# Attention product on two 64-column array tiles, statistics and turns reordered, and a last image whose borders and shifted k are made without DMA

## The chip, the cores and the metric

One Trainium2 chip, one of its cores. The metric is the time of one execution on the device in microseconds (us). Engines: TensorE (PE; its weight loads are listed apart as PEld), VectorE (DVE), ScalarE (ACT), GpSimd (POOL), and SyncE (SP), which issues the DMAs. All data are float32. In the trace each float32 matrix instruction stands as two MATMUL records with a weight load each (16 instructions of a line are "x32"); a transpose stands as one.

## The reference, cut to what matters

```python
# x: (8, 32, 128, 128)
x = x + L0(gn(x))            # gn: every channel of an image to mean 0, variance 1
x = x + L1(gn(x))
def L0(x):                   # ic = 16, n = h*w//2
    phi1 = softmax(conv1x1(x, w_phi).reshape(b, -1), axis=1).reshape(b, c, n)
    g1 = softmax(conv1x1(x, w_g).reshape(b, -1), axis=1).reshape(b, c, n)
    theta = conv1x1(x, w_theta).reshape(b, c, n)
    att = einsum('bcn,bdn->bcd', g1, phi1)
    return conv1x1(einsum('bcd,bdn->bcn', att, theta).reshape(b, ic, h, w), w_mask)
def L1(x):
    q, k = split(conv(x, w_qk, stride 3, no padding))      # 42 x 42, normalised per image
    attn[i, j] = einsum('bchw,bdhw->bdc', q_pad shifted by (i, j), k)    # 5 x 5 shifts
    ak = conv(attn, weight)                                # 3 x 3 taps, normalised
    kern = weight + ak * temperature                       # a 3x3 kernel for each image
    return relu(conv(x, kern, padding 1))
```

## The kernel before, in words

An image lies on 128 partitions: 2 halves of its rows, by 2 parities of the row, by 32 channels, with 4096 elements each (8 chunks of 512). The program goes in steps; step t does the first stage of image t, the kernel-making of image k = t-1 and the final convolution of image c = t-2, all interleaved by hand, so that nothing but the written order and semaphores sets what runs when. Steps 0 and 1 have no convolution yet (matmuls without use, `idle`, stand in for it), step 8 has only the kernel-making of image 7 and the convolution of image 6, and step 9 only the convolution of image 7.

On TensorE a step runs in this order. `make_logits` (L457, 32x32 tiles) and `turn_logits` (L473, transposes; ScalarE takes their results through the exponential). The strided convolution that makes q and k (`strided_conv`, L486). `attend` (L524): 16 instructions of 128 contracted rows, 128 stationary and 128 moving columns, summed into one 128x128 block of PSUM, of which VectorE keeps the four 32x32 blocks on the diagonal (L867). `turn` (L499): transposes of q and k, which ScalarE copies out as kT (L976), kT_ends (L978) and qT. k is needed at five shifts; SyncE makes four of them by copying kT and kT_ends to other partitions (`shift_k`, L352, eight DMAs). `apply_rounds` (L534) makes x1, the image after the first stage. `correlate` (L509) sums q against the shifted k, `correlate_weight`, `kernel_norms` and `place_kernel` (L448) turn the sums into the image's kernel `conv_w`, which VectorE and ScalarE spread. Between all these stand the 24 units of the convolution of image c (`conv_units`, L405, one unit is two 512-column instructions on two 64-column tiles, L415); `fill(n)` (L570) issues the next n of them, and `fill(CHUNKS*K)` the rest. `finish(n)` on VectorE (L713) empties a finished chunk; a chunk's first unit waits until the chunk two before it has been emptied.

The last part of a step on TensorE is `kernel_norms`, fill(2), `place_kernel`, the mean of x1's means over partitions (`column_mean` at L684), fill(3), the mean of its variances (L688), and the rest of the units. From these VectorE (L722, L729, L834) and GpSimd (L1049) make mean, 1/deviation and `neg_mr`, which is computed in the next step, behind the first `take_logits` (L821). With it ScalarE writes the normalised x1 into both halves of `band` (`normalise_band`, L935 to L942), where the half of each image's rows lies that it has itself; the neighbouring rows are copied in from the other partitions of `band` by six DMAs (`halos`, L326). `strided_conv` of the next step waits for these (L488):

```python
            def strided_conv(b, slot):
                pe.wait_ge(band_halo, per(b, 96, 96))
```

In step 8 VectorE writes one half of the band (L735) and ScalarE the other, and the order is fill 3, 4, 2, 1 and 5, the strided convolution, and then `turn`, fill 2 and so on (L582 to L689), with the same halos and the same `shift_k` by DMA.

Of the kernel before, what the change touches and what calls it, by code (L numbers as in the profile page):

```python
# [33 lines left out]
K = 3  # L34
# [32 lines left out]
CONSTS = (("ident", P), ("blocks", P), ("average", P), ("ones", P), ("fold", HALVES * C), ("qk_of", 2),  # L67
# [21 lines left out]
def build(nc, x, consts, weights, out):  # L89
# [4 lines left out]
    with ExitStack() as ctx:  # L94
# [23 lines left out]
        att_sb = sb("att_sb", [P, P])  # L118
        y1_sb = sb("y1_sb", [P, 64])
# [59 lines left out]
        ps_att = mats[:, 0:P]  # L179
        ps_y1 = mats[:, 0:64]  # L180
# [53 lines left out]
        band_halo = sem("band_halo")  # L234
        qk_bank = sem("qk_bank")
# [74 lines left out]
        def _(sp):  # L310
# [93 lines left out]
        def _(pe):  # L404
            def conv_units(b, slot):  # L405

                for c in range(CHUNKS):
                    for kw in range(K):
                        if c == 0 and kw == 0:
                            pe.wait_ge(conv_w_ready, per(b, 2, 2))  # L410
                            pe.wait_ge(band_halo, per(b, 96, 96))
# [74 lines left out]
            def strided_conv(b, slot):  # L486

                pe.wait_ge(band_halo, per(b, 96, 96))  # L488
# [76 lines left out]
            def step(t, slot, conv=True, kern=True, first=True, ahead=True):  # L565
# [7 lines left out]

                def idle(n):
# [22 lines left out]
                fill(2)  # L597
# [3 lines left out]
                fill(1)  # L601
                if first:
# [39 lines left out]
                if first:  # L642
                    pe.wait_ge(y1_out, per(t, 1, 1))
                    nc.tensor.matmul(ps_z, weight("theta"), y1_sb[:], start=True, stop=True
# [26 lines left out]
                if kern:  # L671
# [4 lines left out]
                    fill(2)  # L676
                    idle(2)
                    place_kernel(k)
# [6 lines left out]
                fill(3)  # L685
                idle(1)
                if first:
# [7 lines left out]
        def _(dve):  # L695
# [112 lines left out]
            def step(t, slot, conv=True, kern=True, first=True, ahead=True):  # L808
# [14 lines left out]

                def x1_stats_bn(chunks):
# [14 lines left out]
                if kern and not first:  # L839
                    normalise_band(k, 1 - slot)  # L840
# [87 lines left out]
        def _(act):  # L928
# [140 lines left out]
def constants():  # L1069
# [4 lines left out]
    made["blocks"][:] = p[:, None] // C == p[None] // C  # L1074
# [66 lines left out]
```

## Time and profile before

| | us |
|---|---|
| median of 3 runs (516.24 to 517.93) | 516.62 |
| the profiled execution, its own time | 517.91 |
| its span in the profile | 516.0 |
| TensorE busy in the span (93%) | 480.9 |
| VectorE, ScalarE, GpSimd busy | 246.1, 198.8, 25.1 |

Busy time and span belong to the one profiled execution; 1.9 us of its time lie outside the span. The granted clock of TensorE was 0.99 over the span (1.00 is the higher of its two levels, 2.4 GHz). A busy TensorE does not tell that every record was needed so long: matmuls overlap, and the start of the next record is the better mark. In the rows below a start is counted from the span's start.

### The profile page before, as it was taken

The numbers are of one execution on the slowest core, as the hardware profiler recorded it, in microseconds if no ns is written. First come the engines' busy times: TensorE is split into PE (matmuls) and PEld (weight loads), VectorE is DVE, ScalarE is ACT, GpSimd is POOL, SyncE is SP. The second block draws the span as 40 slices with busy tenths as digits, with TensorE's granted clock in tenths as the row PEclk, the third lists the DMA queues.
The fourth block names the chain that finished last, engine by engine and source line by source line (L and its number), as shares of the span: only waits on it lengthen the run. The fifth ranks groups of instructions, "written<-read, shape, count | busy, mean of one in ns | idle before, by whom it ended". The sixth has DMA issues, their size and how long they took to land.

```text
span 516.0 us, 8368 instructions
## 1 busy us (share of the span) xinstructions
PE 480.9 (93%) x3404; PEld 231.2 (45%) x3404; DVE 246.1 (48%) x674; ACT 198.8 (39%) x401; POOL 25.1 (5%) x37
## 2 busy tenths in 40 slices
PE   5997999999999999999999999999999999977895
PEld 2372464524563455333653455345533365323542
DVE  6748443465167616564466516761655026510222
ACT  1043545355342724373435434272437343303100
POOL 1000001000010001000100001000100000000000
PEclk9999899999999999999999999999999999989999
DMA  8802751277139714784348713981416430754144
GB/s 233 187 0 63 146 119 55 55 164 168 29 86 241 166 45 112 155 193 103 97 102 201 164 37 81 240 174 33 114 42 143 102 93 22 163 123 112 43 97 108
DMA packets 52727, 59.50 MB, mean 115 GB/s; under 512 B 5889, under 2 KB 43217, under 8 KB 51665
## 3 DMA queue, kind: packets, MB, share of 16 engines
q1 hardware_dynamic: 52688, 58.97, 48.9%
q8 instruction: 27, 0.44, 0.3%
q14 instruction: 12, 0.09, 0.1%
HBM read 17.98 MB, written 16.78 MB: 67 GB/s over the span
## 4 chain that ended last, share of the span: by engine, by line
PE 59%; ACT 12%; DVE 9%; DMA 8%; SPq 6%; issue 4%; POOL 1%; POOLq 0%; ACTq 0%; DVEq 0%
PE conv_ps L415 16%; PE wide L493 11%; ACT band L941 7%; DMA band<-band 7%; PE mats L513 5%; PE mats L529 5%; PE wide L546 5%; SPq L340 3%; PE wide L467 3%; PE conv_ps L578 3%; ACT raw L1006 3%; DVE bn L828 3%; SPq L362 2%; PE conv_ps L430 2%; PE wide L482 2%
## 5 line engine op out<-in xcount | busy, mean ns | idle before, releaser
L415 PE MATMUL conv_ps<-band,conv_w 128*64 128x512 f32 x768 | 182.1, 602 | 1.9 <-DVE x L713 1.9
L415 PEld LDWEIGHTS conv_ps<-band,conv_w 128*64 128x64 f32 x768 | 49.3, 135 | 81.1 <-issue 71.6
L941 ACT ACTIVATE band<-x,neg_mr,rstd 64x4096 f32<-64x4096 f32 x15 | 57.1, 3805 | 42.9 <-DVE neg_mr L834 42.7
L493 PE MATMUL wide<-band,weight_sb 128*64 128x462 f32 (+1 forms) x192 | 59.2, 773 | 6.1 <-DMA band<-band 5.1
L713 DVE SCALAR_TENSOR_TENSOR x<-conv_ps,x 128x512 f32<-128x512 f32 x64 | 43.8, 685 | 44.3 <-PE conv_ps L415 44.0
L1006 ACT ACTIVATE raw<-wide,neg_max 128x512 f32<-128x512 f32 x64 | 43.1, 686 | 48.6 <-PE wide L482 48.6
L1023 ACT ACTIVATE x<-wide,mean_x 128x512 f32<-128x512 f32 x64 | 39.5, 686 | 57.9 <-PE wide L546 57.8
L828 DVE BATCH_NORM_STATS2 bn<-x 128x6 f32<-128x512 f32 x64 | 40.1, 681 | 34.0 <-ACT x L1023 34.0
L821 DVE TENSOR_SCALAR_CACHE_REDUCE raw<-wide 128x512 f32<-128x512 f32 x64 | 40.9, 687 | 11.1 <-PE wide L467 11.0
L863 DVE COPY sums<-cols 128x2 f32<-128x2 f32 x8 | 1.3, 159 | 82.2 <-PE cols L624 82.2
L740 DVE BATCH_NORM_STATS2 bn<-xin 128x6 f32<-128x512 f32 x64 | 38.9, 679 | 3.0 <-DMA xin<-x 3.0
L513 PE MATMUL mats<-kT,qT 128*128 128x160 f32 x224 | 34.2, 312 | 2.9 <-DMA kT<-kT_ends 2.8
L493 PEld LDWEIGHTS wide<-band,weight_sb 128*64 128x64 f32 x192 | 15.7, 147 | 46.7 <-issue 34.5
L513 PEld LDWEIGHTS mats<-kT,qT 128*128 128x128 f32 x224 | 32.3, 198 | 8.9 <-DMA kT<-kT_ends 6.5
L963 ACT COPY qk<-wide 128x168 f32<-128x168 f32 (+1 forms) x48 | 10.5, 292 | 64.8 <-PE wide L493 64.8
L482 PE MATMUL wide<-const_sb,raw 128*128 128x128 f32 x256 | 34.5, 278 | 0.5 <-ACT raw L1006 0.5
L546 PE MATMUL wide<-xin,apply_w 64*32 64x512 f32 x512 | 33.0, 598 | 0.6 <-ACT x L1023 0.6
L482 PEld LDWEIGHTS wide<-const_sb,raw 128*128 128x128 f32 x256 | 27.8, 141 | 12.9 <-ACT raw L1006 7.3
L529 PEld LDWEIGHTS mats<-raw 128*128 128x128 f32 x256 | 29.5, 192 | 8.3 <-issue 7.5
L578 PE MATMUL conv_ps<-const_sb 128*128 128x512 f32 x64 | 32.5, 626 | 0.0
L529 PE MATMUL mats<-raw 128*128 128x128 f32 x256 | 31.0, 278 | 0.5 <-ACT raw L1006 0.5
L757 DVE TENSOR_SCALAR xin<-xin,mean_x,rstd 128x1024 f32<-128x1024 f32 x32 | 24.8, 809 | 0.3
(95 smaller groups left out, 355.3 us busy)
## 6 DMA issues: line engine op xcount, KB each, us to landing
out<-x SPq DMA_DIRECT2D x128, 128.0 KB, 2.4
band<-band SPq DMA_DIRECT2D x32, 503.8 KB, 6.1
xin<-x SPq DMA_DIRECT2D x28, 512.0 KB, 8.6
kT<-kT SPq DMA_DIRECT2D x16, 196.0 KB
kT<-kT_ends SPq DMA_DIRECT2D x16, 196.0 KB
xin<-x SPq DMA_DIRECT2D x8, 192.0 KB, 4.5
weight_sb<-weights SPq DMA_DIRECT2D x1, 816.5 KB, 8.3
xin<-x SPq DMA_DIRECT2D x4, 128.0 KB, 5.4
```

Source lines behind the costliest of these rows:

```text
L415: mm = nc.tensor.matmul(conv_ps[64 * h:64 * h + 64, c % CONV_BANKS, :], conv_w[slot][:, h, kw, :], band[slot][h][:, PPC * c:PPC * (c + 1), ...
L482: mm = nc.tensor.transpose(wide[:, 2 * (i % 2) + m, g * P:(g + 1) * P], raw[:, s, 2 * m + h, g * P:(g + 1) * P], ident)
L493: mm = nc.tensor.matmul(wide[64 * h:64 * h + 64, u, 0:n * Q2], w_qk[:, 2 * h + u, kw, :], band[slot][h][:, g0:g0 + 3 * (n - 1) + 1:3, 1 + ...
L513: nc.tensor.matmul(ps_corr, qT[:, h, hl:hl + 4, :], kT[:, :, h, hl, :], start=(n == 0), stop=(n == len(CORR_STEPS) - 1))
L529: mm = nc.tensor.matmul(ps_att, logits[:, r, 1, 4 * i:4 * i + 4, :], logits[:, r, 0, 4 * i:4 * i + 4, :], start=(r == 0 and i == 0), stop= ...
L546: mm = nc.tensor.matmul(wide[p0:p0 + C, 2 * (m % 2) + s, :], apply_w[64 * s:64 * s + 64, C * h:C * (h + 1)], rows[64 * s:64 * s + 64, 2 * ...
L578: nc.tensor.matmul(conv_ps[:, 0, :], ident, const_sb[:, 0:BANK], start=True, stop=True)
L713: V.scalar_tensor_tensor(y, conv_ps[:, c % CONV_BANKS, :].rearrange("p (g w) -> p g w", w=W), 0.0, y, ALU.max, ALU.add).then_inc(y_out, 1)
L821: V.tensor_scalar(raw[:, (n % 4) // 2, 2 * (n // 4) + n % 2, :], wide[:, n % 4, :], 0.0, None, ALU.add, ALU.max, accum_out=mx[:, n:n + 1]) ...
L828: ins = V.bn_stats(bn[1][:, n, :], x1[t % 3][:, PPC * n:PPC * (n + 1), :])
L941: A.activation(band[slot][h][own_rows, :, 1:1 + W], x1[b % 3][own_rows], ACT.Identity, bias=neg_mr[own_rows], scale=rstd[1][own_rows]).the ...
L1006: A.activation(logits[:, r, i, :, IC * h:IC * (h + 1)], turned_in[:, i], ACT.Exp, bias=neg_max[:, i:i + 1], accum_out=part[:, i, n:n + 1]) ...
```

## The change

1. `attend` gives each 64 of the 128 rows of the block to its own 64-column tile: 32 instructions with 64 stationary and 64 moving columns in place of 16 with 128 and 128. What fell outside the two 64x64 blocks on the diagonal is no longer computed (it was masked away). The block mask, att_sb and y1_sb become half as large, and the product that makes y1 has 64 columns, the one that makes z 64 contracted rows.
2. `turn_logits` 2 and 3 stand together behind fill(3), instead of fill(2), turn 2, fill(1), turn 3.
3. At the end of a step: `kernel_norms`, fill(1), the mean of means, fill(2), `place_kernel`, the mean of variances at once, and then the rest. VectorE takes the mean straight after the kernel is made, and computes `neg_mr` in the same step ahead of finish(7). ScalarE's `normalise_band` now waits by itself until the convolution that reads the same band buffer is done.
4. In step 8 five of the six halo copies are made by VectorE and ScalarE straight from x1, one stays a DMA; k is shifted by four TensorE products with a shifted identity (`move_k`, 448 columns each), which VectorE copies out; and the order is a new one. The constants get two columns of zeros on each side of the identity for this.

Core of the diff (memory shapes, semaphores' declarations and constants are left out):

```diff
@@ SyncE, step
-                if kern:
-                    halos(k, 1 - slot, (0, 1) if first else (1, 0))
+                if kern and first:
+                    halos(k, 1 - slot, (0, 1))
+                elif kern:
+                    sp.wait_ge(band_own[0], per(k, 1, 1))
+                    sp.dma_start(band[1 - slot][0][96:128, 0:PAIRS - 1], band[1 - slot][0][0:32, 1:PAIRS]
+                                 ).then_inc(band_halo, 16)
...
                 if kern:
                     q_halos(k)
+                if kern and first:
                     shift_k(k)
@@ TensorE
+            def move_k(j, bank):
+                src = kT[:, HALO] if j in (1, 3) else kT_ends[:, int(j > HALO)]
+                a = CONST_AT["ident"][0] + HALO - j
+                nc.tensor.matmul(wide[0:QP, bank, 0:2 * QB * C], const_sb[0:QP, a:a + QP],
+                                 src.rearrange("p h n c -> p (h n c)"), start=True, stop=True).then_inc(k_moved, 1)
...
                     for i in range(8):
-                        mm = nc.tensor.matmul(
-                            ps_att, logits[:, r, 1, 4 * i:4 * i + 4, :], logits[:, r, 0, 4 * i:4 * i + 4, :],
-                            start=(r == 0 and i == 0), stop=(r == 1 and i == 7))
+                        for u in range(2):
+                            pairs = slice(4 * i + 2 * u, 4 * i + 2 * u + 2)
+                            mm = nc.tensor.matmul(
+                                ps_att[64 * u:64 * u + 64, :], logits[:, r, 1, pairs, :], logits[:, r, 0, pairs, :],
+                                start=(r == 0 and i == 0), stop=(r == 1 and i == 7))
...
+                if kern and not first:
+                    fill(10)
+                    pe.wait_ge(x1_out, per(k, CHUNKS, CHUNKS))
+                    strided_conv(k, 1 - slot)
+                    fill(1)
+                    pe.wait_ge(qk_out, per(k, 2, 2))
+                    turn(k, (0, 1), range(QB))
+                    fill(1)
+                    pe.wait_ge(k_turned, per(k, 2, 1))
+                    move_k(1, 3)
+                    fill(2)
+                    pe.wait_ge(turned_out, per(k, 2, 1))
+                    move_k(3, 0)
+                    pe.wait_ge(k_turned, per(k, 2, 2))
+                    move_k(0, 1)
+                    pe.wait_ge(k_moved_out, 1)
+                    move_k(4, 3)
+                    fill(1)
...
+                    turn(k, (2,), (-2, -1, QB, QB + 1))
+                    fill(1)
...
+                    pe.wait_ge(k_moved_out, 4)
+                    correlate()
+                    correlate_last()
+                    fill(1)
+                    correlate_weight(k)
+                    fill(1)
+                    kernel_norms(k)
+                    fill(3)
+                    place_kernel(k)
+                    fill(CHUNKS * K)
+                    return
...
-                fill(2)
+                fill(3)
                 idle(2)
                 if first:
                     turn_logits(t, 2)
-                fill(1)
-                if first:
                     turn_logits(t, 3)
...
-                    fill(2)
-                    idle(2)
-                    place_kernel(k)
+                    fill(1)
...
                     column_mean(own[1][:, 0:1], ps_mean, y_own, t, y_mean)
-                fill(3)
+                fill(2)
                 idle(1)
+                if kern:
+                    place_kernel(k)
                 if first:
                     column_mean(spread[1][:], ps_var, y_spread, t, y_var)
@@ VectorE, last image
+                    normalise_band(k, 1 - slot)
+                    finish(0)
+                    copy_rows(bd[1][0:32, 1:PAIRS, 1:1 + W], xs[96:128, 0:PAIRS - 1], 96)
+                    finish(1)
+                    copy_rows(bd[1][32:64, 0:PAIRS - 1, 1:1 + W], xs[64:96, 1:PAIRS], 64)
+                    copy_rows(bd[0][96:128, PAIRS - 1:PAIRS, 1:1 + W], xs[64:96, 0:1], 64
+                              ).then_inc(band_copied[1], 1)
+                    finish(2)
+                    finish(3)
+                    moved(1, 1)
...
@@ VectorE, step
-                if kern:
-                    dve.wait_ge(y_rstd, per(k, 1, 1))
-                    V.scalar_tensor_tensor(neg_mr[:], mean[1][:], -1.0, rstd[1][:], ALU.mult, ALU.mult
-                                           ).then_inc(y_neg, 1)
...
                 if first:
+                    mean_offset(1, t, y_link, y_mean, mean[1], y_spread)
                     finish(5)
                 if kern:
                     spread_kernel(k, 1 - slot)
                 if first:
-                    mean_offset(1, t, y_link, y_mean, mean[1], y_spread)
+                    variance(1, t, y_var, y_vareps)
                 finish(6)
                 if first:
-                    variance(1, t, y_var, y_vareps)
+                    dve.wait_ge(y_rstd, per(t, 1, 1))
+                    V.scalar_tensor_tensor(neg_mr[:], mean[1][:], -1.0, rstd[1][:], ALU.mult, ALU.mult
+                                           ).then_inc(y_neg, 1)
                 finish(7)
@@ ScalarE
                 act.wait_ge(y_neg, per(b, 1, 1))
+                if b >= 2:
+                    act.wait_ge(conv_bank, per(b - 2, CHUNKS, CHUNKS))
...
+                if kern and not first:
+                    for dst, rows in ((band[1 - slot][0][64:96, 1:PAIRS, 1:1 + W], x1[k % 3][32:64, 0:PAIRS - 1]),
+                                      (band[1 - slot][1][0:32, 0:1, 1:1 + W], x1[k % 3][32:64, PAIRS - 1:PAIRS])):
+                        ins = A.activation(dst, rows, ACT.Identity, bias=neg_mr[32:64], scale=rstd[1][32:64])
+                    ins.then_inc(band_copied[0], 1)
```

What the change moves. First TensorE in the middle of step 3 (lines of the kernel before: L482 turn_logits, L415 units, L493 strided convolution, L529 attend, L503 turn), before:

```order
L482 MATMUL wide<-const_sb,raw 128x128 x8
L415 MATMUL conv_ps<-band,conv_w 64x512 x2
L482 MATMUL wide<-const_sb,raw 128x128 x8
L415 MATMUL conv_ps<-band,conv_w 64x512 x4
L493 MATMUL wide<-band,weight_sb 64x462 x6
L493 MATMUL wide<-band,weight_sb 64x420 x6
L529 MATMUL mats<-raw 128x128 x16
```

and now (L507, L440, L518 and L556 are the same operations):

```order
L440 MATMUL conv_ps<-band,conv_w 64x512 x6
L507 MATMUL wide<-const_sb,raw 128x128 x16
L440 MATMUL conv_ps<-band,conv_w 64x512 x4
L518 MATMUL wide<-band,weight_sb 64x462 x6
L518 MATMUL wide<-band,weight_sb 64x420 x6
L556 MATMUL mats<-raw 64x64 x32
```

The unit between the two turns has moved ahead of them, and attend has twice the instructions on half the columns and half the rows of the result.

Then VectorE at the end of step 3 (L713 finishes, L781 spreads the kernel, L724 to L726 mean and offset, L731 variance, L821 take_logits of step 4, L834 neg_mr), before:

```order
L772 SCALAR_TENSOR_TENSOR kern_sb<-mats,kfac,weight_sb 96x128 x3
L713 SCALAR_TENSOR_TENSOR x_0<-conv_ps,x_0 128x512
L781 COPY conv_w<-mats 32x192
...
L724 COPY mean<-cols 128x1
L725 TENSOR_TENSOR offs<-own,mean 128x1
L726 SCALAR_TENSOR_TENSOR spread<-offs,own 128x1
L713 SCALAR_TENSOR_TENSOR x_0<-conv_ps,x_0 128x512
L731 TENSOR_SCALAR vareps<-cols 128x1
L713 SCALAR_TENSOR_TENSOR x_0<-conv_ps,x_0 128x512
L821 TENSOR_SCALAR raw,mx<-wide 128x512
L834 SCALAR_TENSOR_TENSOR neg_mr<-mean,rstd 128x1
```

and now:

```order
L835 SCALAR_TENSOR_TENSOR kern_sb<-mats,kfac,weight_sb 96x128 x3
L787 COPY mean<-cols 128x1
L788 TENSOR_TENSOR offs<-own,mean 128x1
L789 SCALAR_TENSOR_TENSOR spread<-offs,own 128x1
L776 SCALAR_TENSOR_TENSOR x_0<-conv_ps,x_0 128x512
L844 COPY conv_w<-mats 32x192
...
L794 TENSOR_SCALAR vareps<-cols 128x1
L776 SCALAR_TENSOR_TENSOR x_0<-conv_ps,x_0 128x512
L1024 SCALAR_TENSOR_TENSOR neg_mr<-mean,rstd 128x1
L776 SCALAR_TENSOR_TENSOR x_0<-conv_ps,x_0 128x512
L884 TENSOR_SCALAR raw,mx<-wide 128x512 x4
```

The mean has moved ahead of the spreading of the kernel, and neg_mr from behind the first take_logits of the next step to a place ahead of the last finish of this one.

Last, TensorE in step 8 (L518 strided convolution, L528 turn, L427 move_k, L440 units, L538 correlate) as it is now; before, the sixteen units of L415 x32, one of them still step 7's, stood ahead of the strided convolution, and no row of 448 columns was there:

```order
L440 MATMUL conv_ps<-band,conv_w 64x512 x26
L518 MATMUL wide<-band,weight_sb 64x462 x6
L518 MATMUL wide<-band,weight_sb 64x420 x6
L440 MATMUL conv_ps<-band,conv_w 64x512 x2
L528 MATMUL wide<-const_sb,qk 128x128 x7
L440 MATMUL conv_ps<-band,conv_w 64x512 x2
L427 MATMUL wide<-kT,const_sb 128x448
L440 MATMUL conv_ps<-band,conv_w 64x512 x4
L427 MATMUL wide<-kT,const_sb 128x448
L427 MATMUL wide<-kT_ends,const_sb 128x448 x2
L440 MATMUL conv_ps<-band,conv_w 64x512 x2
L528 MATMUL wide<-const_sb,qk 128x128 x4
```

Ten units of step 8 (with three of step 7, x26) stand ahead of the strided convolution now; the other units fill the places between it and the correlation.

## Rows read from the trace of the kernel before

**Rows 1.** Windows, strided convolution to strided convolution (length, busy by engine, clock, DMA share, GB/s)

```profile
126.27:181.68 55.41, 54.40 (x416) 26.28 (x416) 29.25 (x81) 24.57 (x51) 3.05 (x4) 1.00 0.55 129
237.14:293.33 56.19, 54.40 (x417) 26.30 (x417) 30.49 (x85) 25.83 (x53) 3.04 (x4) 1.00 0.57 132
```

**Rows 2.** Waits of PE, whole span: us in total, times, longest

```profile
PE wide L493 <- DMA band<-band: 5.1, 6, 2.7
PE mats L513 <- DMA kT<-kT_ends: 2.8, 2, 2.3
```

**Rows 3.** Timeline of PE, attend and what follows it: start, length, idle before

```profile
188.94 3.84 PE L529 MATMUL mats<-raw 128*128 128x128 f32 x32
192.61 0.93 PE L503 MATMUL wide<-const_sb,qk 128*128 128x128 f32 x7
```

**Rows 4.** Timeline of PE's weight loads, attend and two units

```profile
188.93 3.65 PEld L529 LDWEIGHTS mats<-raw 128*128 128x128 f32 x32 [1.09 <-issue]
...
193.58 0.20 PEld L415 LDWEIGHTS conv_ps<-band,conv_w 128*64 128x64 f32 x4
194.07 0.14 PEld L415 LDWEIGHTS conv_ps<-band,conv_w 128*64 128x64 f32 x2 [0.29 <-issue]
```

**Rows 5.** Timeline of PE: tiled products at other widths

```profile
207.01 1.28 PE L519 MATMUL mats<-kT,qT 128*32 128x160 f32 x28
...
490.05 20.82 PE L415 MATMUL conv_ps<-band,conv_w 128*64 128x512 f32 x96 [1.95 <-DVE x L713]
```

**Rows 6.** Timeline of PE: one unit and one turn between others

```profile
177.47 1.08 PE L415 MATMUL conv_ps<-band,conv_w 128*64 128x512 f32 x4
178.48 1.10 PE L482 MATMUL wide<-const_sb,raw 128*128 128x128 f32 x8
```

**Rows 7.** Timeline of PE at a step's end

```profile
211.43 0.33 PE L445 MATMUL cols<-ksq,const_sb 96*96 96x1 f32 x2
...
214.47 0.47 PE L453 MATMUL mats<-const_sb,kern_sb 96*128 96x96 f32 x3 [0.84 <-DVE kern_sb L772]
...
219.06 1.14 PE L467 MATMUL wide<-xin,weight_sb 32*32 32x512 f32 x32
```

**Rows 8.** Timeline of DVE at the same step's end

```profile
212.56 0.14 DVE L762 TENSOR_SCALAR knrm<-cols 96x1 f32<-96x1 f32 x1
...
213.55 0.86 DVE L772 SCALAR_TENSOR_TENSOR kern_sb<-mats,kfac,weight_sb 96x128 f32<-96x128 f32 x3
```

**Rows 9.** Timeline of ACT: both halves of the band

```profile
221.20 7.63 ACT L941 ACTIVATE band<-x,neg_mr,rstd 64x4096 f32<-64x4096 f32 x2 [5.33 <-DVE neg_mr L834]
```

**Rows 10.** Windows around it: the last two figures are DMA share and GB/s

```profile
221.00:223.00 2.00, 2.00 (x15) 0.58 (x14) 1.97 (x10) 1.80 (x1) 0.00 (x0) 1.00 1.13 331
223.00:225.00 2.00, 2.00 (x38) 0.59 (x34) 1.44 (x4) 2.00 (x1) 0.00 (x0) 1.00 0.14 41
```

**Rows 11.** Timeline of PE at the end of step 1

```profile
107.27 0.38 PE L425 MATMUL cols<-spread,const_sb 128*128 128x1 f32 x2 [0.66 <-DVE spread L726]
```

**Rows 12.** Timeline of PE in step 8

```profile
441.10 13.96 PE L415 MATMUL conv_ps<-band,conv_w 128*64 128x512 f32 x64
457.77 7.97 PE L493 MATMUL wide<-band,weight_sb 128*64 128x462 f32 x24 [2.72 <-DMA band<-band]
466.48 0.98 PE L503 MATMUL wide<-const_sb,qk 128*128 128x128 f32 x7 [0.73 <-ACT qk L963]
...
475.29 5.71 PE L513 MATMUL mats<-kT,qT 128*128 128x160 f32 x28 [2.33 <-DMA kT<-kT_ends]
```

**Rows 13.** Window of the strided convolution of step 8 (columns as in rows 1, clock before the DMA share)

```profile
457.77:466.48 8.71, 7.97 (x25) 2.09 (x25) 0.00 (x0) 1.33 (x7) 0.00 (x0) 0.80 0.14 35
```

**Rows 14.** Timeline of DVE in step 8

```profile
443.02 2.42 DVE L735 TENSOR_SCALAR band<-x,mean,rstd 64x4096 f32<-64x4096 f32 x1
```

**Rows 15.** The page: a group (busy, mean ns) and a DMA (KB, us to landing)

```profile
L713 DVE SCALAR_TENSOR_TENSOR x<-conv_ps,x 128x512 f32<-128x512 f32 x64 | 43.8, 685 | 44.3 <-PE conv_ps L415 44.0
...
band<-band SPq DMA_DIRECT2D x32, 503.8 KB, 6.1
```

More of the change, by code:

```diff
@@ L64 @@
 RUNS = (((0, QH // 2 + 1, 1), (2, QH // 2, 0)), ((0, QH // 2 + 1, 0), (1, QH // 2, 1)))
-CONSTS = (("ident", P), ("blocks", P), ("average", P), ("ones", P), ("fold", HALVES * C), ("qk_of", 2),
+CONSTS = (("left", 2), ("ident", P), ("right", 2), ("blocks", 64), ("average", P), ("ones", P), ("fold", HALVES * C), ("qk_of", 2),
           ("same_out", K * C),
@@ L117, in build @@
         kT_ends = sb("kT_ends", [QP, 2, HALVES, QB, C])
-        att_sb = sb("att_sb", [P, P])
-        y1_sb = sb("y1_sb", [P, 64])
+        att_sb = sb("att_sb", [P, 64])
+        y1_sb = sb("y1_sb", [64, 64])
         apply_w = sb("apply_w", [P, HALVES * C])
@@ L178, in build @@
         conv_ps = ps("conv_ps", [P, CONV_BANKS, BANK])
-        ps_att = mats[:, 0:P]
-        ps_y1 = mats[:, 0:64]
+        ps_att = mats[:, 0:64]
+        ps_y1 = mats[0:64, 0:64]
         ps_z = mats[:, 64:128]
@@ L234, in build @@
         band_halo = sem("band_halo")
+        band_copied = [sem(f"band_copied{h}") for h in range(HALVES)]
+        k_moved = sem("k_moved")
+        k_moved_out = sem("k_moved_out")
         qk_bank = sem("qk_bank")
@@ L404, in _, with await_band @@
         def _(pe):
+            def await_band(b):
+                if b < B - 1:
+                    pe.wait_ge(band_halo, per(b, 96, 96))
+                else:
+                    pe.wait_ge(band_halo, per(b, 96, 16))
+                    for h in range(HALVES):
+                        pe.wait_ge(band_own[h], per(b, 1, 1))
+                        pe.wait_ge(band_copied[h], 1)
+            def move_k(j, bank):
[3 more added lines that the diff above has]
+                                 src.rearrange("p h n c -> p (h n c)"), start=True, stop=True).then_inc(k_moved, 1)
             def conv_units(b, slot):
@@ L410, in conv_units @@
                             pe.wait_ge(conv_w_ready, per(b, 2, 2))
-                            pe.wait_ge(band_halo, per(b, 96, 96))
+                            await_band(b)
                         if kw == 0:
@@ L486, in strided_conv @@
             def strided_conv(b, slot):
-                pe.wait_ge(band_halo, per(b, 96, 96))
+                await_band(b)
                 for u in range(2):
@@ L572, in fill @@
                         next(units, None)
+                if kern and not first:
[16 more added lines that the diff above has]
+                    fill(1)
+                    pe.wait_ge(q_halo, per(k, 32, 32))
+                    pe.wait_ge(q_dup, per(k, 2, 2))
+                    turn(k, (2,), (-2, -1, QB, QB + 1))
+                    fill(1)
+                    pe.wait_ge(qk_sq2, per(k, 1, 1))
+                    nc.tensor.matmul(ps_nrm, const("ones"), sq2[:], start=True, stop=True
+                                     ).then_inc(nrm_done, 1)
+                    pe.wait_ge(turned_out, per(k, 2, 2))
+                    pe.wait_ge(k_moved_out, 4)
[9 more added lines that the diff above has]
+                    return
                 def idle(n):
@@ L643, in step @@
                     pe.wait_ge(y1_out, per(t, 1, 1))
-                    nc.tensor.matmul(ps_z, weight("theta"), y1_sb[:], start=True, stop=True
+                    nc.tensor.matmul(ps_z, weight("theta", 64), y1_sb[:], start=True, stop=True
                                      ).then_inc(z_done, 1)
@@ L822, in take_logits, with last_image, moved, copy_rows @@
                                         ALU.add, ALU.max, accum_out=mx[:, n:n + 1]).then_inc(logit_out, 1)
+                def last_image(finish):
+                    def moved(n, j):
+                        dve.wait_ge(k_moved, n)
+                        V.tensor_copy(kT[:, j].rearrange("p h n c -> p (h n c)"),
+                                      wide[0:QP, (3, 0, 1, 3)[n - 1], 0:2 * QB * C]).then_inc(k_moved_out, 1)
+                    bd, xs = band[1 - slot], x1[k % 3]
+                    def copy_rows(dst, src, p0):
+                        return V.tensor_scalar(dst, src, mean[1][p0:p0 + C], rstd[1][p0:p0 + C],
+                                               ALU.subtract, ALU.mult)
+                    normalise_band(k, 1 - slot)
[8 more added lines that the diff above has]
+                    moved(1, 1)
+                    moved(2, 3)
+                    moved(3, 0)
+                    moved(4, 4)
+                    finish(4)
+                    dve.wait_ge(qk_sq, per(k, 1, 1))
+                    V.tensor_scalar(sq2[:], const("qk_of"), sq[:], None, ALU.mult).then_inc(qk_sq2, 1)
+                    dve.wait_ge(nrm_done, per(k, 1, 1))
+                    V.tensor_scalar(nrm[:], ps_nrm, EPS_L2 * EPS_L2, None, ALU.max).then_inc(nrm_max, 1)
+                    dve.wait_ge(nrm_inv, per(k, 1, 1))
+                    V.tensor_tensor(qk_scale[:], inv_nrm[:, 0:1], inv_nrm[:, 1:2], ALU.mult
+                                    ).then_inc(qk_scaled, 1)
+                    finish(5)
+                    kernel_norm(k)
+                    make_kernel(k)
+                    finish(6)
+                    spread_kernel(k, 1 - slot)
+                    finish(7)
                 def x1_stats_bn(chunks):
@@ L839, in step @@
                 if kern and not first:
-                    normalise_band(k, 1 - slot)
+                    last_image(finish)
+                    return
                 finish(0)
```

2 lines of the change are left out of this document (1 added, 1 removed).

## The prediction

> **What bounds the kernel now.** I read the windows from one strided convolution to the next first: TensorE is busy 54.40 of 55.41 to 56.19 us [rows 1], so a middle step is TensorE's own work plus little waiting. The list of TensorE's waits and the timeline of a step's end then show which waiting: 0.84 us for the kernel ahead of `place_kernel` [rows 7], and what is left of a window, 0.2 to 0.95 us, ahead of the strided convolution, mostly for the halo DMAs [rows 1, 2]. Step 8 is different: TensorE waits 2.72 us for the halos, 0.73 for q and k, 2.33 for the shifted k [rows 12] and 1.95 before the last convolution [rows 5]. So work taken from TensorE in a step counts in full as long as the band is there in time, and in step 8 it is the waits that are for sale.
>
> **Attend.** Before, it runs from 188.94 to 192.61, 3.67 us for 32 records, 0.115 each [rows 3]. The weight loads of these records cover the same stretch (3.65 us, [rows 4]), so loading and streaming 128 columns go on side by side, and neither alone is the bound. Now there are 64 records, but 64 columns are loaded and 64 streamed, on two tiles. That two 64-column tiles stream side by side shows in the last convolution: 96 records of 512 columns in 20.82 us, 0.434 for a pair, where 512 columns at 0.115 for 128 would be 0.46 for one [rows 5]. That two tiles load side by side shows in four loads of 64 columns taking 0.20 us where two take 0.14: 0.06 for a further pair [rows 4]. So a pair should cost half of 0.115, 0.0575, and 32 pairs 1.84 us; with the 0.14 of a change of tile size (below) 1.98. I take a gain of 1.7. The other end is no gain, 3.67, should load and stream of such small tiles not overlap. In steps 2 to 7 attend lies on TensorE's path with no wait behind it that would keep the gain: `turn` needs q and k from ScalarE, but the shifted k, the den chain and y1 all start from records behind attend and move along with it. In steps 0 and 1 half of attend runs ahead of the last exponentials and only the other half counts, 0.9. Sum: 6 x 1.7 + 2 x 0.9 = 12.0 us less.
>
> A rule speaks against this. The trace has 3.67, so here measurement and rule differ, and I follow the measurement.
>
> **y1 and z.** The product for z has now 64 contracted rows between two of 128, which may add up to two changes of tile size; none would be 0. I take 0.15 in seven steps, 1.0 more.
>
> **Turns together.** A unit set between two turns takes 1.01 us from start to start [rows 6], against 0.867 in an unbroken run (20.82 over 24 units, [rows 5]): 0.14 for a change of tile size. Two changes go: 0.29 a step. The second turn needs the first exponentials of ScalarE; they are at work while the now three units run, so it waits for nothing. Counted where TensorE is the bound, five steps: 1.45 less.
>
> **The end of a step.** From `kernel_norms` (211.43) to the next `make_logits` (219.06) are 7.63 us [rows 7]. On VectorE the statistics end about when L762 starts (212.56) and the kernel is ready at 213.55 + 0.86 = 214.41 [rows 8]. Now: kernel_norms to 211.7, one unit (1.01) to 212.7, mean of means at 212.8 for 0.3, since L762 must end first; two units (1.87) to 215.0, when the kernel has been there for half a microsecond; place and the mean of variances 0.6 to 215.6, three units to 218.35. The wait of 0.84 is filled, and a new one of about 0.1 comes. VectorE empties chunk 5 behind the mean now, at 215.6, just when the last three units want it; should it be later, each tenth counts. Gain 0.7 in six steps: 4.4 us less.
>
> **The band.** ScalarE starts the band 2.14 us after `make_logits` starts (219.06 to 221.20) and needs 7.63 for both halves [rows 7, 9], and the next strided convolution starts at 237.14 [rows 1]: 18.1 us after `make_logits`, nearly all of it TensorE's own path. Now neg_mr is ready about a microsecond before the last unit ends, and the band starts as the units end, some 2 us earlier. TensorE's path gets only 0.29 shorter there. So the waits ahead of the strided convolution go: 5.1 less the 2.7 of step 8 [rows 2], plus the 0.95 in the second window that the list has elsewhere, 3.3 us less. What is queued behind the new wait of ScalarE for the convolution is the band itself, then the exponentials, which have not started by then; VectorE's wait for 1/deviation holds up finish(7), which has to wait for the last unit anyway.
>
> **The end of step 1.** There the mean of variances waits 0.66 us for VectorE [rows 11], behind the spreading of the kernel, and two idle matmuls ahead of `place_kernel` go. Between 0.66 and the 2 us by which the band starts earlier I take 1.2 less.
>
> **Step 8.** Its units start at 441.10 + 1.0 = 442.1 [rows 12]. Now ten units end 8.8 us later. VectorE needs 0.7 to finish step 7, 2.42 for its half [rows 14], and then two copies of 31/32 of that length, 2.35 each, a short one of 0.2 and two finishes of 0.69 [rows 15]: 9.4 us. ScalarE needs 3.8 for its half and as much for a copy, 7.9. The one DMA starts at 4.0 and landed in 6.1 with others beside it [rows 15]; alone I put it at 5. So the strided convolution starts at about 9.45, a wait of 0.65 in place of 2.72. The shifts by TensorE cost 4 x 448 columns, at 0.115 for 128 and two records each 0.8 apiece, 3.2 us, and some 0.4 for more changes of tile size. They remove the 2.33, and units standing between remove the 0.73 and the 1.95. Also the strided convolution took 7.97 instead of 7.26 (181.68 to 188.94, [rows 1, 3]) and the correlation 5.71 instead of 28 x 160 columns at 0.115 for 128, 4.0: behind its wait the first was granted a mean clock of 0.80 [rows 13], so part of it ran at the lower of the two levels, and shorter waits should leave both at the upper. Sum: 2.07 + 2.33 + 0.73 + 1.95 + 0.7 + 1.7 - 3.6 = 5.9 us less. VectorE's four copies of shifted k lie beside units and finishes that are not due yet.
>
> **Sum.** -12.0 + 1.0 - 1.45 - 4.4 - 3.3 - 1.2 - 5.9 = -27.25 us. The profiled execution took 517.91, so 490.7 on its scale; it lay 1.3 above the median of the runs shown, so against 516.62 I forecast 489.4 us.
>
> **Rivals.** (1) Attend gains nothing, because load and stream of small tiles come one behind the other, 0.06 + 0.06 a pair: 32 x 0.115 is 3.7 again, and the time 489.4 + 12.0 = 501.4. For it: no row has tiles with so little to stream. Against it: [rows 4]. That is the rule of the page above.
>
> (2) A record has a least cost. The densest long run of records on tiles is L519, 28 in 1.28 us [rows 5], 0.046 each; at that price attend is 64 x 0.046 = 2.9 us, the gain less than half of mine, and the time 489.4 + 7 x 0.95 = 496. Against it: these records stream 160 columns, four at a time, which alone fills 0.036 each. The Trainium skill, "TensorEngine Tiling (Array Packing)", section "Instruction Overhead", points this way: it says each matmul carries some 60 cycles and advises against tiling a dimension that is already small.
>
> (3) The halos keep the strided convolution waiting. The DMA engines are full until 223 (share 1.13), then nearly idle (0.14) until the halos come [rows 10]. Halos 2 to 3 us earlier meet loads and stores still under way; if the band is ready no sooner than before, 18.1 to 18.7 us after `make_logits`, TensorE waits 0.4 to 1.1 more than I have in six steps: 492 to 496.
>
> (4) Slower. If the two tiles do not run side by side and a 64-column record costs what a 128-column one does, attend takes 64 x 0.115 = 7.4 us, 3.7 more in six steps and 1.8 in two: 25.8 us, against 15.25 gained elsewhere, about 527. It decides from an attend of about 5.9 us on, 0.09 a record. Against it: 0.217 a record in the last convolution [rows 5].
>
> (5) Step 8 gains little, because VectorE's copies to other partitions run at half the speed of the row I took: 4.7 more, 494.
>
> **How the numbers follow.** My forecast 0.66, (1) 0.07, (2) 0.10, (3) 0.10, (4) 0.02, (5) 0.05. The range reaches down to 484.5 (attend at 1.7 us, no cost for z, no wait in step 8) and up to 499, which holds (2), (3) and (5) and leaves (1) and (4) out. About 0.3% is what a measurement here can tell from no change. Faster by more 0.97, within 0.01, slower by more 0.02.
>
> **What would show it.** In the profile of the changed kernel: attend with 64 records from start to the turn in 1.9 to 2.1 us (2.9 for rival 2, 3.7 for 1); windows between strided convolutions of 52.5 to 53, with no wait ahead of them; `place_kernel` without a wait; ScalarE's band starting with `make_logits`, not 2 us behind; in step 8 the strided convolution some 9.5 us behind its first unit, and no wait ahead of the correlation. I am wrong if the windows stay above 54, or if the time from the first unit of step 8 to the end is above 70 us (before 73.9, by my sum 68).

## The result and the profile after

| | before | changed |
|---|---|---|
| median of 4 runs each (lowest to highest), us | 517.27 (516.24 to 518.23) | 494.22 (492.63 to 495.53) |
| profiled execution, its own time and span, us | 517.91, 516.0 | 493.74, 491.6 |

The ratio is 0.9555, with a 95% interval of 0.9525 to 0.9584. The profiled execution lost 24.2 us, against 27.25 in the sum.

The windows of the profile after, from one strided convolution to the next (length, busy time of PE, PEld, DVE, ACT and POOL, granted clock, DMA share, GB/s), and last the strided convolution of step 8 alone:

```profile
121.45:173.80 52.35, 52.32 (x450) 24.98 (x450) 29.77 (x83) 25.09 (x51) 3.04 (x4) 1.00 0.61 145
226.17:278.53 52.36, 52.32 (x450) 24.66 (x447) 29.82 (x83) 25.09 (x51) 3.04 (x4) 1.00 0.60 139
432.31:440.44 8.13, 8.13 (x26) 2.85 (x28) 0.58 (x1) 0.67 (x3) 0.00 (x0) 0.75 0.01 2
```

Beside [rows 1] these windows are 3.1 and 3.8 us shorter, and no more than 0.04 us is left in them in which TensorE is not busy. The last of the five middle windows (330.90 to 383.99) takes 53.09, with a wait of 0.65 us for the shifted k in it. TensorE's timeline of step 3 shows where that comes from:

```profile
128.59 2.05 PE L556 MATMUL mats<-raw 128*64 128x64 f32 x64
130.57 0.99 PE L528 MATMUL wide<-const_sb,qk 128*128 128x128 f32 x7
...
149.67 0.33 PE L470 MATMUL cols<-ksq,const_sb 96*96 96x1 f32 x2
...
150.96 0.36 PE L450 MATMUL cols<-own,const_sb 128*128 128x1 f32 x2
...
153.12 0.47 PE L478 MATMUL mats<-const_sb,kern_sb 96*128 96x96 f32 x3
...
156.48 1.14 PE L492 MATMUL wide<-xin,weight_sb 32*32 32x512 f32 x32
```

Attend lasts from 128.59 to 130.57, 1.98 us against 3.67 [rows 3]. The step's end, from 149.67 to 156.48, lasts 6.81 against 7.63 [rows 7], and `place_kernel` (L478) carries no wait. ScalarE begins the band 0.2 us behind `make_logits`, once the units have ended, where it was 2.14 behind [rows 7, 9]:

```profile
156.69 7.64 ACT L1047 ACTIVATE band<-x,neg_mr,rstd 64x4096 f32<-64x4096 f32 x2 [2.16 <-PE conv_ps L440]
```

The list of TensorE's waits over the whole span (total, times, longest) no longer names a DMA of the band. From it, two waits of step 8 that were not there before (L518 and the units, L440), the wait of attend's second half for the exponentials of steps 0 and 1, which keeps half of its gain there as the prediction had it, and the one wait for the shifted k that is left, in step 6 [rows 2]:

```profile
PE wide L518 <- DVE band L897: 3.8, 1, 3.8
...
PE mats L556 <- ACT raw L1117: 1.9, 2, 0.9
PE conv_ps L440 <- DVE x L776: 1.4, 1, 1.4
PE mats L538 <- DMA kT<-kT_ends: 0.7, 1, 0.7
```

TensorE in step 8 (first and last of these rows reach into its neighbours: three units of step 7 stand in the first, and the correlation ends the stretch):

```profile
415.54 10.52 PE L440 MATMUL conv_ps<-band,conv_w 128*64 128x512 f32 x48
427.44 1.08 PE L440 MATMUL conv_ps<-band,conv_w 128*64 128x512 f32 x4 [1.38 <-DVE x L776]
432.31 8.13 PE L518 MATMUL wide<-band,weight_sb 128*64 128x462 f32 x24 [3.80 <-DVE band L897]
...
451.28 4.05 PE L538 MATMUL mats<-kT,qT 128*128 128x160 f32 x28
```

And VectorE, which it waits for:

```profile
419.11 2.42 DVE L798 TENSOR_SCALAR band<-x,mean,rstd 64x4096 f32<-64x4096 f32 x1
421.55 0.69 DVE L776 SCALAR_TENSOR_TENSOR x<-conv_ps,x 128x512 f32<-128x512 f32 x1
422.28 4.40 DVE L897 TENSOR_SCALAR band<-x,mean,rstd 32x3968 f32<-32x3968 f32 x1
...
427.42 4.75 DVE L897 TENSOR_SCALAR band<-x,mean,rstd 32x3968 f32<-32x3968 f32 x2
```

The half band is 4096 elements a partition in 2.42 us, 0.59 ns each. The first copy is 3968 elements in 4.40 us, 1.11 ns each, nearly twice that; the second takes 4.40 as well, and the row shows 4.75 with the short third one, 0.34, behind it. The chunk that is emptied between the two (finish(1), L776) is emptied late for the same reason, and a unit waits 1.38 us for it. The strided convolution then waits 3.80 us and is granted a clock of 0.75 (the window above): 7.94 us from its start to that of the next record, 440.25.

The whole difference can be laid out by starts:

| stretch of the program | before | changed | difference |
|---|---|---|---|
| start to strided convolution of step 2 | 126.27 | 121.45 | -4.8 |
| from there to that of step 7 (five windows) | 278.8 | 262.5 | -16.3 |
| from there to the first unit of step 8 | 37.0 | 34.3 | -2.7 |
| from there to the end of the span | 73.9 | 73.3 | -0.6 |

(The first unit of step 8 is at 415.54 plus three units at 0.867 and one change of tile size of 0.14, 418.28.) So 23.8 us were gained up to step 8, where the sum had 21.35, and step 8 gave 0.6 where the sum had 5.9.

### The profile page after: what moved, and what is told of

Read it like the earlier page. It is cut to its first block, busy times and chain, and to the rows that moved or that the text cites. A ratio compares the mean times of both kernels' runs of the same rounds, so it can differ in the third digit from the quotient of the medians.

```text
span 491.6 us, 8889 instructions
## 1 busy us (share of the span) xinstructions
PE 465.9 (95%) x3664; PEld 216.2 (44%) x3664; DVE 257.4 (52%) x681; ACT 202.8 (41%) x403; POOL 25.1 (5%) x37
## 4 chain that ended last, share of the span: by engine, by line
PE 85%; DVE 6%; ACT 3%; SPq 2%; DMA 2%; issue 1%; POOL 0%; ACTq 0%; POOLq 0%
PE conv_ps L440 33%; PE wide L518 12%; PE mats L538 6%; PE wide L507 6%; PE wide L573 5%; PE conv_ps L643 4%; PE wide L492 4%; PE mats L556 3%; PE wide L528 2%; ACT raw L1117 2%; PE mats L544 2%; DVE band L897 2%; PE cols L450 2%; DVE bn L932 1%; DMA xin<-x 1%; PE mats L462 1%
## 5 line engine op out<-in xcount | busy, mean ns | idle before, releaser
L440 PE MATMUL conv_ps<-band,conv_w 128*64 128x512 f32 x768 | 181.5, 602 | 1.6 <-DVE x L776 1.4
L440 PEld LDWEIGHTS conv_ps<-band,conv_w 128*64 128x64 f32 x768 | 48.3, 135 | 85.5 <-issue 74.7
L776 DVE SCALAR_TENSOR_TENSOR x<-conv_ps,x 128x512 f32<-128x512 f32 x64 | 43.9, 686 | 57.7 <-PE conv_ps L440 57.1
L518 PE MATMUL wide<-band,weight_sb 128*64 128x462 f32 (+1 forms) x192 | 59.2, 773 | 3.8 <-DVE band L897 3.8
L518 PEld LDWEIGHTS wide<-band,weight_sb 128*64 128x64 f32 x192 | 15.0, 148 | 44.0 <-issue 40.3
L507 PE MATMUL wide<-const_sb,raw 128*128 128x128 f32 x256 | 33.2, 276 | 0.5 <-ACT raw L1117 0.5
L538 PEld LDWEIGHTS mats<-kT,qT 128*128 128x128 f32 x224 | 30.7, 190 | 6.2 <-issue 3.6
L538 PE MATMUL mats<-kT,qT 128*128 128x160 f32 x224 | 32.4, 302 | 0.7 <-DMA kT<-kT_ends 0.7
L1069 ACT COPY qk<-wide 128x168 f32<-128x168 f32 (+1 forms) x48 | 10.5, 292 | 54.4 <-PE wide L518 54.4
L507 PEld LDWEIGHTS wide<-const_sb,raw 128*128 128x128 f32 x256 | 27.9, 140 | 8.1 <-ACT raw L1117 7.2
L1160 POOL TENSOR_TENSOR rstd<-vareps,half_power 128x1 f32<-128x1 f32 x16 | 8.8, 549 | 269.3 <-DVE vareps L794 269.3
L492 PE MATMUL wide<-xin,weight_sb 32*32 32x512 f32 x512 | 20.9, 628 | 1.0 <-DVE xin L820 1.0
```

Of the source, the lines that this page charges most:

```text
L440: mm = nc.tensor.matmul(conv_ps[64 * h:64 * h + 64, c % CONV_BANKS, :], conv_w[slot][:, h, kw, :], band[slot][h][:, PPC * c:PPC * (c + 1), ...
L492: mm = nc.tensor.matmul(wide[C * j:C * (j + 1), q, :], weight("logit")[C * q:C * (q + 1), :], xin[slot][C * q:C * (q + 1), n, :], start=Tr ...
L507: mm = nc.tensor.transpose(wide[:, 2 * (i % 2) + m, g * P:(g + 1) * P], raw[:, s, 2 * m + h, g * P:(g + 1) * P], ident)
L518: mm = nc.tensor.matmul(wide[64 * h:64 * h + 64, u, 0:n * Q2], w_qk[:, 2 * h + u, kw, :], band[slot][h][:, g0:g0 + 3 * (n - 1) + 1:3, 1 + ...
L538: nc.tensor.matmul(ps_corr, qT[:, h, hl:hl + 4, :], kT[:, :, h, hl, :], start=(n == 0), stop=(n == len(CORR_STEPS) - 1))
L776: V.scalar_tensor_tensor(y, conv_ps[:, c % CONV_BANKS, :].rearrange("p (g w) -> p g w", w=W), 0.0, y, ALU.max, ALU.add).then_inc(y_out, 1)
```

## The experiments

Two theories stood for the slow copies. A: the form of the access decides; the copy writes 31 separate rows (the band's rows have margins) from a source whose 31 rows are one unbroken run. B: the partitions decide; it reads 32 partitions and writes 32 others.

**30 rows and 1 row.** The changed kernel, with

```
-  copy_rows(bd[1][0:32, 1:PAIRS, 1:1 + W], xs[96:128, 0:PAIRS - 1], 96)
+  copy_rows(bd[1][0:32, 1:PAIRS - 1, 1:1 + W], xs[96:128, 0:PAIRS - 2], 96)
+  copy_rows(bd[1][0:32, PAIRS - 1:PAIRS, 1:1 + W], xs[96:128, PAIRS - 2:PAIRS - 1], 96)
```

and the second copy cut in the same way.

> The changed kernel with VectorE's two long copies of step 8 cut into 30 rows and 1 row each; nothing else. Theory A (an odd number of destination rows makes such a copy run at half speed): the 30-row pieces take 30/32 of 2.42 = 2.27 us instead of 4.40, the single rows some 0.34, as the short copy does now; the strided convolution of step 8 starts about 3.7 us earlier against its first unit, its wait falls from 3.80 to some 1.5 us and it takes 7.3 instead of 7.9 us: about 489.8 us. Theory B (the copy is slow because it goes to other partitions, or has 32 of them): the pieces take 30/31 of 4.40 = 4.26 us, plus 0.34 for each single row, and the time is 494 to 495 us, no better than the changed kernel.

488.41 us, ratio 0.9462 (0.9422 to 0.9501). VectorE's two copies and the strided convolution:

```profile
421.37 2.54 DVE L897 TENSOR_SCALAR band<-x,mean,rstd 32x3840 f32<-32x3840 f32 x2
...
424.65 2.88 DVE L897 TENSOR_SCALAR band<-x,mean,rstd 32x3840 f32<-32x3840 f32 x3
```
```profile
427.68 7.33 PE L518 MATMUL wide<-band,weight_sb 128*64 128x462 f32 x24 [1.67 <-DVE band L897]
```

The same data to the same partitions now take 2.54 us in place of 4.40. The wait for the chunk is gone, the other fell from 3.80 to 1.67, and the strided convolution takes 7.13 us to the next record (434.81) where it took 7.94, at a granted clock of 1.00. B falls.

**126 and 2 columns.** All 31 rows again, but 126 columns and then 2, so that the source is broken into 31 rows as the destination is (the first copy is shown; the second is cut in the same way):

```
+  copy_rows(bd[1][0:32, 1:PAIRS, 1:W - 1], xs[96:128, 0:PAIRS - 1, 0:W - 2], 96)
+  copy_rows(bd[1][0:32, 1:PAIRS, W - 1:1 + W], xs[96:128, 0:PAIRS - 1, W - 2:W], 96)
```

> The changed kernel with the same two copies kept at 31 rows but cut into columns 0 to 125 and 126 to 127, so that neither side is one unbroken run any more and source and destination both have 31 rows. Theory A in the form that the Trainium skill gives it (VectorE: DVE Perf Modes: outermost counts both even, or equal): the long pieces take 31 x 126 elements at 0.59 ns = 2.3 us and the time is as in the kernel with 30 rows and 1, about 490. Theory A in the plain form (any odd count is slow): 31 x 126 at 1.11 ns = 4.3 us, and 494 to 495. Theory B: 4.3 us and 494 to 495 as well.

489.05 us in its one run. VectorE:

```profile
422.31 2.62 DVE L897 TENSOR_SCALAR band<-x,mean,rstd 32x3906 f32<-32x3906 f32 x2
```

So 31 rows alone do not make it slow; 31 rows written from one unbroken run do.

**The own half in 31 rows.** The run with 30 and 1 rows, with the half band on VectorE's own partitions, until now one instruction of 32 rows, in two:

```
+  for g0, g1 in ((0, PAIRS - 1), (PAIRS - 1, PAIRS)):
+      ins = V.tensor_scalar(band[slot][1][64:128, g0:g1, 1:1 + W], x1[b % 3][64:128, g0:g1], ...
```

> The run with 30 and 1 rows, with one edit more: the half band that VectorE makes on its own 64 partitions, which was one instruction of 32 rows at 2.42 us, is cut into 31 rows and 1 row. Theory (the number of rows sets the speed): the 31-row instruction takes 4.3 to 4.4 us although it crosses no partitions, both long copies start 2 to 2.2 us later, and the time is 490 to 491 us. Rival (the crossing of partitions sets it): it takes 2.35 us and the time stays at 488.4 to 488.7 us.

491.47 us, ratio 0.9502 (0.9456 to 0.9548). From the first unit of step 8 (417.86) to the end (488.9) are 71.0 us, against 68.8 in the run with 30 and 1 rows. VectorE's half band, and the first copy behind it:

```profile
418.69 4.67 DVE L799 TENSOR_SCALAR band<-x,mean,rstd 64x3968 f32<-64x3968 f32 x2
...
424.11 2.54 DVE L899 TENSOR_SCALAR band<-x,mean,rstd 32x3840 f32<-32x3840 f32 x2
```

The slow form now appears on 64 partitions that are not crossed, and the fast one on the crossing: A is shown from both sides.

**Eleven units.** The run with 30 and 1 rows, with fill(11) in place of fill(10) ahead of the strided convolution of step 8.

> The run with 30 and 1 rows, with eleven units of the last but one convolution ahead of the strided convolution of step 8 in place of ten. Theory: a unit of some 0.9 us is taken out of the 1.67 us that the strided convolution still waited for VectorE's copies, and nothing later gets longer, so the wait falls to 0.8 us and the time to 487.5 us. Rival: the unit is missed later as cover for a wait, and the time stays at 488.4 us.

488.36 us, ratio 0.9436 (0.9394 to 0.9479). The strided convolution:

```profile
428.56 7.33 PE L518 MATMUL wide<-band,weight_sb 128*64 128x462 f32 x24 [0.81 <-DVE band L897]
```

Its wait fell by 0.86, and from the first unit of step 8 (418.24) to the end (486.2) are 68.0 us, again against 68.8 (417.37 to 486.2). The medians cannot tell 0.9 us apart. Both versions beat the changed kernel by 5 to 6 us, worked out from the ratios, and this one has the lowest ratio of all that were run.

**Attend alone.** The kernel before with part 1 of the change (the loop of attend, the half block mask, att_sb, y1_sb and the product for z), and nothing else.

> The kernel before with the change of attend alone (two 64-column tiles, smaller mask, y1 and z); order and step 8 as before. By the working of the prediction: attend 1.98 instead of 3.67 us in six steps and half of that gain in two, 12 us less, and 0.15 to 0.3 us a step given back at z: 506 to 507 us against 517.3. Rival: in the order of before the gain is partly lost, because the band or the shifted k comes too late once attend is short; then the waits ahead of the strided convolution or of the correlation grow by up to 1.7 us a step, and the time lies between 508 and 516.

503.75 us, ratio 0.9764 (0.9714 to 0.9813), 13.1 us less. Attend there:

```profile
129.65 2.05 PE L531 MATMUL mats<-raw 128*64 128x64 f32 x64
131.64 0.98 PE L503 MATMUL wide<-const_sb,qk 128*128 128x128 f32 x7
```

1.99 us again. By its starts the five middle windows took 271.6 us, 7.25 less than before: 1.45 a step, which is the 1.69 of attend less 0.24 for what it costs elsewhere. Six steps at that price and two at the 0.9 of the prediction give 10.5. The profiled execution also had 56.0 us from the strided convolution of step 8 (444.84) to the end of its span (500.8), where before has 58.2, with the same waits in it: 2.2 us that are the clock's and not attend's, since here the strided convolution and the correlation of step 8 were both granted 1.00, and before 0.80 over the first [rows 13] and 0.70 over the second. Together that is 12.7, which is why the time lies below the 506 to 507 us that were expected.

**Order alone.** The kernel before with the turns together and the new step end; attend and step 8 as they were.

> The kernel before with the reordered step end and the turns put together, but attend and step 8 as before. Theory by the terms of the sum: turns 1.45, step end 4.4, band waits 3.3, end of step 1 1.2, in all 10 to 11 us less: 506 us. By the run with the changed attend alone (13.1 us less) and the run with step 8 as before (491.0) the reorder should be worth 517 - 13 - 491 = 13 us: 504 us. Rival: the two parts are not additive, because the reorder needs the time that a shorter attend leaves; then it is 509 us or more.

505.31 us, ratio 0.9771 (0.9716 to 0.9825), 12.6 less. The product of this ratio and that of attend alone is 0.954; the run that has both (next) has 0.9501, with an interval that holds 0.954. The middle windows took 270.5 us, 8.35 less. The two parts together give 15.6 of the 16.3 in the table: they add up.

**Step 8 as before**, all the rest of the change in place.

> The changed kernel with step 8 put back as it was (six halo DMAs, shifted k by DMA, the old order), the other parts kept. Theory now: the new step 8 is worth only about half a microsecond, since from its first unit to the end of the span the changed kernel needs 73.3 us against 73.9 before: 494 to 495.5 us, not to be told from the changed kernel. Rival, the prediction's own term: 5.9 us, 500 us.

491.0 us, ratio 0.9501 (0.946 to 0.9543), below the 494 to 495.5 us that were expected: the new step 8 as written is worth nothing, perhaps less than nothing (the changed kernel's interval is 0.9525 to 0.9584). Its six runs lie apart, four at 490.5 to 491.5 and two at 494.4. The profiled one was of the latter; beside the order alone, which has the same step 8, it shows why. Windows of the strided convolution, of the stretch up to the last convolution, and of the last convolution, first here and then in the order alone:

```profile
432.74:440.71 7.97, 7.97 (x24) 2.03 (x24) 0.00 (x0) 0.67 (x3) 0.00 (x0) 0.79 0.16 39
440.71:465.05 24.34, 19.21 (x123) 11.66 (x123) 4.18 (x15) 6.51 (x21) 1.24 (x2) 0.93 0.30 82
465.05:488.00 22.95, 22.41 (x96) 7.76 (x96) 5.79 (x9) 0.00 (x0) 0.00 (x0) 0.93 0.38 92
```
```profile
446.41:453.74 7.33, 7.33 (x24) 1.68 (x24) 0.00 (x0) 0.67 (x3) 0.00 (x0) 1.00 0.17 42
453.74:476.39 22.65, 17.53 (x122) 9.98 (x123) 4.19 (x15) 6.51 (x21) 1.24 (x2) 1.00 0.33 88
476.39:498.00 21.61, 20.82 (x96) 8.11 (x96) 5.99 (x9) 0.00 (x0) 0.00 (x0) 1.00 0.40 98
```

The same records, behind waits of the same length (2.60 and 2.64 us ahead of the strided convolution), took 0.64, 1.68 and 1.59 us longer where the clock had fallen, 3.9 together.

**Attend as before**, all the rest of the change in place.

> The changed kernel with attend again as 16 records of 128 by 128 (and the two small products behind it as before); everything else of the change stays. Theory: the 1.98 us of the split attend against 3.67 count in full in every step of the eight but the last, less 0.2 us for the product behind it, so the time is 494.2 + 12 to 13 = 506 to 507 us. Rival: the shorter attend only gave VectorE and ScalarE less cover, and part of its gain is lost again in later waits; then it is 498 to 503 us.

507.74 us, ratio 0.9807 (0.9767 to 0.9847). Against the changed kernel's 0.9555 that is 2.5% of 517, 13.0 us. Five middle windows took 270.6 us, 8.1 more than in the changed kernel: 1.62 a step, or 1.54 without the longer waits for the shifted k in two of them (0.62 and 0.42 us, against the one of 0.65 in the changed kernel). The rival, that part of attend's gain is lost in later waits, falls. Here too a part of the 13 is clock: in step 1 of the profiled execution 12 records of the units took 4.92 us where the changed kernel has 2.80:

```profile
108.28:113.12 4.84, 4.84 (x22) 1.24 (x12) 2.53 (x8) 4.81 (x2) 0.00 (x0) 0.55 0.82 171
```

A granted clock of 0.55 is almost all of it at the lower level.

## Why the prediction was right, and where it was not

**Attend** came as worked out: 1.98 us for 64 records, 0.062 for a pair, and 1.45 to 1.54 us a step net of what follows, against 1.7 less 0.15. Rival (1) had 3.7, rival (2) 2.9 and rival (4) 7.4; none has anything left. The rule that spoke against the change as the prediction read it, a weight load overlapping only with matmuls in other rows (the Trainium skill, "TensorE: Matmul & The Clock Gate", section "The mechanism"), does not hold for these products: their loads all go to 128 rows, and they cover the same stretch as the products, as this row of the weight loads shows:

```profile
128.59 1.91 PEld L556 LDWEIGHTS mats<-raw 128*64 128x64 f32 x62 [0.40 <-issue]
```

The advice against tiling a dimension that is already small (the Trainium skill, "TensorEngine Tiling (Array Packing)", section "Instruction Overhead"), on which rival (2) leaned, does not bear on 64 columns here: the tiled attend takes 1.98 us where the untiled one took 3.67.

**Turns, step end and band** gave a little more than their sum. Of the 3.3 us for the band, 0.84 was a wait ahead of the strided convolution of step 2, which lies outside the five middle windows. For these the terms are 8.5 for attend, less 0.75 for z, and 1.45, 3.65 and 2.5: 15.3 us, and 16.3 were measured; the order alone has 8.35 where its three terms give 7.6. The step's end gave 0.82 in the step shown, where the sum took 0.73 (its own working, 219.06 less 218.35, makes 0.71); that is half a microsecond of the one that came on top, and the other half is not traced. Rival (3), late halos, is out: no wait of TensorE names them in a middle step. The strided convolution follows `make_logits` by 17.3 us (156.48 to 173.80), under the 18.1 of before (219.06 to 237.14): 0.23 of the difference is the wait for the halos that stood there, 0.29 the two changes of tile size at the turns, and the rest, 0.24, is not traced.

**Up to the strided convolution of step 2** the gain was 4.8, where the terms (attend 1.8, end of step 1 1.2, the first wait for the band 0.84, less 0.15 for z) make 3.7. The end of step 1, in TensorE's timeline of the changed kernel:

```profile
100.28 0.33 PE L470 MATMUL cols<-ksq,const_sb 96*96 96x1 f32 x2 [0.43 <-ACT kern_sq L1052]
...
103.70 1.14 PE L492 MATMUL wide<-xin,weight_sb 32*32 32x512 f32 x32
```

3.42 us against 5.16 before (102.42 to 107.58 in the same view), 1.74 less; the term of 1.2 was small. The turns count in step 1 too (0.29), which the sum left out. With both, 4.5 is explained, and the rest is less than this stretch varies by: in the six kernels that differ in step 8 alone it took 120.38 to 121.51 us.

**Step 8 is the step that failed**: "two copies of 31/32 of that length, 2.35 each". The price was taken from the right operation on the wrong form. They took 4.40 us each, and the short one 0.34 where 0.2 was put down, so that TensorE waited 1.38 and 3.80 us, 5.18, instead of 0.65, and the strided convolution took 7.94 us where 7.26 was put down for it, at the lower clock behind the long wait: 4.53 and 0.68, 5.2 of the 5.3 us that are missing. The strided convolution began 14.0 us behind the first unit of the step (418.28 to 432.31) and not some 9.5, and from that unit to the end are 73.3 us. The prediction had named more than 70 as a sign that it was wrong, and that sign came. The median, 494.22, is 4.8 us above the forecast of 489.4 and stands at the 494 of rival (5), which had a chance of 0.05; that rival's size was right, and its reason, the other partitions, was wrong.

That the total misses by less than this step is luck: step 8 gave 5.3 us less than its term, the program ahead of it 2.4 more than its terms, and so 24.2 came out of 27.25.

The rest of the term for step 8 held: from the end of the strided convolution to the end of the span are 51.35 us, by the sum 51.3 (68 less 9.45 and 7.26), with no wait ahead of the correlation. With the copies in a fast form the step takes 68.8 us, by the sum 68.

A second, smaller flaw is in the same term. Of its 5.9 us, 0.7 and 1.7 were for records that ran at the lower clock in the execution read. Step 8 as before takes 75.4 us from its first unit in one profile (417.21 to 492.6), 73.9 in that of before and 71.6 in the order alone (430.84 to 502.4), by what the clock did. So some 2.4 us of the gain were for sale in one execution and not in another. Against the 71.6 us of the execution in which the clock stayed up, the 68.8 of the new step with its copies in a fast form are 2.8 us less, about half of the 5.9.

The Trainium skill, "VectorE: DVE Perf Modes", section "Mode 2×_2P — use both read ports for one tensor", would have priced the copies. It says that an operation with one source, all of it in SBUF, takes two elements a cycle only where the outermost count is even, or odd and equal for source and destination. The runs agree, once an unbroken source is counted as one run: 0.59 ns an element in the half band with 32 rows, 2.54 us for 30 rows with the one row behind, 2.62 for 31 rows on both sides, and 1.11 ns for 31 rows from an unbroken run, wherever the partitions lie.

## What to carry to other kernels

A duration may be taken from another row only if the form is the same: the number of rows and whether they touch, on both sides, belong to the form as much as the number of elements. Price a gain of clock apart from a gain of work, since the same waits cost it in one execution and not in the next. On an engine that is busy all the time, terms read from one step add up over the steps, here to within a microsecond over five of them, and a single step with its own order deserves the most care.

## What was not expected of the hardware

- One row less halved VectorE's speed: 4096 elements in 2.42 us as 32 rows, 3968 in 4.40 us as 31. ScalarE showed nothing like it; its own half with 4096 elements took 3.81 us, and its copy of 31 rows to other partitions, with a row of 128 behind it, 4.20:

```profile
418.46 3.81 ACT L1047 ACTIVATE band<-x,neg_mr,rstd 64x4096 f32<-64x4096 f32 x1 [2.16 <-PE conv_ps L440]
422.30 4.20 ACT L1106 ACTIVATE band<-x,neg_mr,rstd 32x3968 f32<-32x3968 f32 x2
```

- Behind the same wait of 2.6 us the strided convolution of step 8 was granted a clock of 0.79 in one execution and of 1.00 in another. What decides that stays open; no run was made to tell it.
